# Two graph layers on 96 nodes: W at the end of the weight stream, and all of h in row form

## The chip, the cores and the metric

One core of a Trainium2 chip runs one launch. The metric is device microseconds (us) of that launch. The inputs are float32 in HBM, and 28 MB of weights of the first layer and 4 MB of the second are read once each.

## The reference

96 nodes with 1024 features go through two layers, each followed by a residual and a layer norm. The first is attention over the graph in 16 heads with seven 1024 x 1024 weight matrices: q, k and v each pass two of them, and the output one. The second is graph attention (GAT) with one weight W and an attention vector a of twice 1024:

```python
q = x @ wq.T + bq ; k = x @ wk.T + bk ; v = x @ wv.T + bv
q2 = q @ wiq.T + biq ; k2 = k @ wik.T + bik ; v2 = v @ wiv.T + biv      # split into 16 heads of 64
attn = softmax(q2 @ k2.T * scale + mask)                                # mask from the 3168 edges
x = layernorm(x + (attn @ v2) @ wo.T + bo)

h = x @ W
al, ar = h @ a[:1024], h @ a[1024:]
e = exp(-leaky_relu(al[src] + ar[dst], 0.1))                            # one for each edge
h_prime = segment_sum(e * h[dst], src) / (segment_sum(e, src) + EPS)
x = layernorm(x + elu(h_prime))
```

The kernel keeps the graph as dense 96 x 96 matrices: `countT`, how often an edge stands in the list, and `absentT`, which marks pairs without an edge. With them, e is a 96 x 96 matrix, `attention`, and h_prime is attention by h.

## The kernel before

Each engine has its own list of instructions, written out by hand (`@block.sync`, `gpsimd`, `scalar`, `vector`, `tensor`), and semaphores hold them together. A list runs strictly in its order, so a wait holds up all that stands behind it.

**The stream.** The seven matrices come in 28 tiles of 256 rows (1 MB; `STREAM`, tiles `T_WQ` = 0, `T_WK` = 4, `T_WIQ` = 8, `T_WIK` = 12, `T_WV` = 16, `T_WIV` = 20, `T_WO` = 24) into six slots of `raw`. A tile is four bands of 32 partitions; SP's queue loads the even bands (L326 to L330), ACT's queue the odd ones (`load`, L315; `LOADS_AT` on L77 says behind which evacuation of ACT each stands, two to three tiles ahead at least). `load_bands` (L285) waits until DVE has read tile n - 6 out of the slot. The four 256-column quarters of W (`load_gat_w`, L308, 1 MB each) follow tiles 14, 15, 16 and 17 (`GAT_W_AFTER`, L67).

**DVE** transposes each tile from `raw` into `wt` in two halves (`transpose_tile`, L605; the instruction is L621), and between the tiles does what else the list says: key comparisons after tiles 6 to 9 (`compare_keys`, L632), a's spread into rows after tiles 13 and 14 (L759), the edges' counts and the mask after tile 15 (`read_edges`, `build_mask`), and the masked scores with their maxima after tiles 18 to 21 (`mask_scores`, L674 and L679).

**PE** multiplies tiles 0 to 19 in column form (`column_products`, L884, matmul L899): the weight is the stationary operand, 64 columns at a time, in two halves of the array. ACT evacuates each (`evacuate`, L474). The edge counts come after tile 12 (L949, L952), the 32 instructions of the scores after tile 17 (L959 to L968), bank by bank. Tiles 20 to 23 (wiv) are multiplied in row form (`row_products`, L904, matmul L913). Then probabilities are transposed (L1011), heads are mixed (`mix_heads`, L976), the mix is divided on DVE (`divide_mix`) and transposed (L984), and the output projection follows (`project`, L989, matmul L999), with a stationary operand of 128 columns. `residual_1` (L729) adds bias and x and gives yT.

**Attention's vector.** POOL multiplies W by a, 14 of 16 products of 128 x 1024 (L431), ACT adds each of them up along the rows (`add_up`, L494), DVE does the other two (`products_with_a`, L699), and POOL adds W's first 384 columns up over k (`wsum`, L433 to L435). So `wa`, W by a, stands beside W as two more columns, and yT by those columns gives the logits without h.

**The second layer** (PE from L1074). yT is multiplied by `wa` and by the first 384 columns of W (`graph_products`, L1044), y is transposed for the statistics (L1082), the mean's part is subtracted as a product of its own (`subtract_mean`, L1052), and the logits are spread over a 96 x 96 matrix (L1091). DVE forms the leaky sums (L816 to L819), ACT the exponentials (L580), DVE `attention` (L822). Only the first 384 columns go as attention by h (L1109); for the other 640, `sum_neighbours` (L1061) multiplies x1 by attention first, ACT copies that (L588), and `summed_products` (L1070) multiplies it by W. ACT's `elu_parts` reads each of the four pieces (L574, L576), DVE adds the residual (`residual_2`, L837 and L840) and the statistics of each (L686), and the last layer norm ends the kernel: L689, L690, POOL's power (L443), two stores.

```python
        PIECES = (slice(0, 3 * P), slice(3 * P, 5 * P), slice(5 * P, 7 * P), slice(7 * P, F))
```

## Time and profile before

| | |
|---|---|
| time, two runs | 148.21 and 149.28 us, median 148.75 us |
| time of the profiled execution | 148.03 us |
| its span, first to last instruction | 146.2 us |
| PE busy | 124.2 us (85%) |
| DVE busy | 104.0 us (71%) |
| POOL, ACT busy | 76.9 us, 53.4 us |
| DMA | 34.75 MB, mean 238 GB/s |

Times in rows are microseconds from the start of the span. PE is TensorE's matmuls, PEld its weight loads, DVE is VectorE, ACT ScalarE, POOL GpSimd, SP SyncE; a q behind a name is the engine's sequencer with its DMA issues. A float32 matmul shows as two instructions. The end of a matmul is modelled, and the last of a group drains beyond the next one's start. PEclk is the granted TensorE clock as a share of 2.4 GHz. "idle before" is the engine's idle time ahead of a group, with what ended most of it.

### The profile page before, as it was taken

The numbers are of one execution on the slowest core, as the hardware profiler recorded it, in microseconds if no ns is written. First come the engines' busy times: TensorE is split into PE (matmuls) and PEld (weight loads), VectorE is DVE, ScalarE is ACT, GpSimd is POOL, SyncE is SP. The second block draws the span as 40 slices with busy tenths as digits, with TensorE's granted clock in tenths as the row PEclk, the third lists the DMA queues.
The fourth block names the chain that finished last, engine by engine and source line by source line (L and its number), as shares of the span: only waits on it lengthen the run. The fifth ranks groups of instructions, "written<-read, shape, count | busy, mean of one in ns | idle before, by whom it ended". The sixth has DMA issues, their size and how long they took to land.

```text
span 146.2 us, 4217 instructions
## 1 busy us (share of the span) xinstructions
PE 124.2 (85%) x1750; PEld 111.1 (76%) x1750; DVE 104.0 (71%) x205; ACT 53.4 (37%) x158; POOL 76.9 (53%) x76
## 2 busy tenths in 40 slices
PE   5867969979856999998399849999999999999920
PEld 5856859858756999997399847778899998877810
DVE  0446766899999998856427999998899025855462
ACT  3202121078827202022101389994864300153210
POOL 6998698999003900000055078899999993100010
PEclk9999999999999999999959999999999999999998
DMA  5999999999999999999999999999200000000003
GB/s 135 264 291 322 343 352 346 349 351 348 350 349 350 347 351 348 351 351 347 350 349 349 350 347 350 349 321 294 86 2 0 0 4 0 0 0 0 4 0 108
DMA packets 36180, 34.75 MB, mean 238 GB/s; under 512 B 2984, under 2 KB 35952, under 8 KB 36160
## 3 DMA queue, kind: packets, MB, share of 16 engines
q1 hardware_dynamic: 17920, 17.37, 38.5%
q10 hardware_dynamic: 17696, 16.98, 37.6%
q8 instruction: 14, 0.23, 0.7%
q0 software_dynamic: 544, 0.12, 0.5%
q14 instruction: 6, 0.05, 0.1%
HBM read 34.06 MB, written 0.39 MB: 236 GB/s over the span
## 4 chain that ended last, share of the span: by engine, by line
PE 25%; DMA 24%; DVE 23%; issue 18%; ACTq 6%; ACT 1%; POOLq 0%; POOL 0%; DVEq 0%
DVE wt L621 16%; PE misc L999 10%; PE wide L913 10%; DMA raw<-in_L_gnn_wk 9%; DMA raw<-in_L_gnn_wv 9%; DMA raw<-in_L_gnn_wq 6%; DVE scratch L632 4%; ACTq L313 2%; ACTq L305 2%; PE acc L976 2%; ACTq L298 1%; PE acc L1044 1%; PE misc L1011 1%; DVE small L686 1%; DVE probs L674 1%
## 5 line engine op out<-in xcount | busy, mean ns | idle before, releaser
L621 DVE STREAM_TRANSPOSE wt<-raw 128x1024 f32<-128x1024 f32 x56 | 65.9, 1220 | 16.9 <-DMA raw<-in_L_gnn_wq 7.0
L431 POOL TENSOR_TENSOR wa_prod<-gat_w_sb,gat_a_all 128x1024 f32<-128x1024 f32 x14 | 32.2, 2322 | 31.7 <-DMA gat_w_sb<-in_L_gnn_W 23.9
L899 PE MATMUL acc<-xT,wt 128*64 128x96 f32 x768 | 37.2, 255 | 8.5 <-DVE wt L621 6.9
L899 PEld LDWEIGHTS acc<-xT,wt 128*64 128x64 f32 x768 | 34.2, 142 | 12.1 <-issue 6.1
L499 ACT ACTIVATE wa_prod<-wa_prod 128x1024 f32<-128x1024 f32 x14 | 14.7, 1053 | 9.3 <-POOL wa_prod L431 6.5
L913 PE MATMUL wide<-wt,vT 128*96 128x256 f32 x64 | 14.5, 380 | 1.9 <-DVE wt L621 1.9
L999 PE MATMUL misc<-qT,wt 128*128 128x96 f32 x128 | 14.9, 276 | 0.0
L999 PEld LDWEIGHTS misc<-qT,wt 128*128 128x128 f32 x128 | 14.7, 192 | 0.1
L899 PE MATMUL acc<-qT,wt 128*64 128x96 f32 x256 | 11.2, 247 | 3.3 <-DVE wt L621 2.1
L913 PEld LDWEIGHTS wide<-wt,vT 128*96 128x96 f32 x64 | 10.1, 163 | 5.0 <-issue 2.0
L899 PEld LDWEIGHTS acc<-qT,wt 128*64 128x64 f32 x256 | 10.7, 137 | 3.8 <-issue 1.7
L899 PE MATMUL acc<-kT,wt 128*64 128x96 f32 x256 | 11.6, 247 | 0.1
L443 POOL TENSOR_TENSOR small<-small 96x1 f32<-96x1 f32 x2 | 1.1, 564 | 19.4 <-DVE small L690 19.4
L899 PEld LDWEIGHTS acc<-kT,wt 128*64 128x64 f32 x256 | 10.8, 137 | 0.7 <-issue 0.5
L505 ACT ACTIVATE apart<-node_ids,edge_cols 128x96 f32<-128x96 f32 x25 | 7.2, 363 | 9.4 <-issue 9.4
L632 DVE SCALAR_TENSOR_TENSOR scratch<-misc,edge_cols,later 128x128 f32<-128x128 f32 x25 | 7.0, 346 | 0.0
L734 DVE SCALAR_TENSOR_TENSOR vT<-misc,biasT,xT 128x96 f32<-128x96 f32 x8 | 2.0, 312 | 6.5 <-PE misc L999 6.5
L415 POOL TENSOR_SCALAR probs<-probs 128x2400 bf16<-128x2400 bf16 x1 | 6.3, 6298 | 0.1
L490 ACT ACTIVATE probs<-probs,small 96x96 f32<-96x96 f32 x16 | 5.8, 366 | 0.4 <-issue 0.4
L435 POOL TENSOR_TENSOR wsum<-wsum,gat_w_sb 128x384 f32<-128x384 f32 x6 | 5.6, 930 | 0.5
L1044 PE MATMUL acc<-gat_w_sb,vT 128*96 128x256 f32 (+1 forms) x32 | 5.8, 328 | 0.0
L837 DVE SCALAR_TENSOR_TENSOR probs<-late,x_nodes 96x256 f32<-96x256 f32 (+2 forms) x4 | 1.7, 421 | 5.6 <-ACT late L574 5.6
(170 smaller groups left out, 163.6 us busy)
## 6 DMA issues: line engine op xcount, KB each, us to landing
raw<-in_L_gnn_wk SPq DMA_DIRECT2D x8, 256.0 KB, 12.2
raw<-in_L_gnn_wk ACTq DMA_DIRECT2D x8, 256.0 KB, 12.9
raw<-in_L_gnn_wiq SPq DMA_DIRECT2D x8, 256.0 KB, 11.6
raw<-in_L_gnn_wiq ACTq DMA_DIRECT2D x8, 256.0 KB, 12.3
raw<-in_L_gnn_wik SPq DMA_DIRECT2D x8, 256.0 KB, 11.1
raw<-in_L_gnn_wik ACTq DMA_DIRECT2D x8, 256.0 KB, 11.3
gat_w_sb<-in_L_gnn_W SPq DMA_DIRECT2D x8, 256.0 KB, 12.1
gat_w_sb<-in_L_gnn_W ACTq DMA_DIRECT2D x8, 256.0 KB, 12.6
```

What stands on the lines that cost most here:

```text
L415: nc.gpsimd.tensor_scalar(src_hot, src_hot, 0.0, None, ALU.is_equal).then_inc(src_hot_ready, 1)
L431: nc.gpsimd.tensor_tensor(wa_prod[:, turn % 2, :], w_cols[:, k, :], gat_a_all[:, side, :], ALU.mult).then_inc(wa_prod_ready, 1)
L435: ins = nc.gpsimd.tensor_tensor(wsum[:, :], wsum[:, :], w_cols[:, k, 0:3 * P], ALU.add)
L490: nc.scalar.activation(probs[:, hh, :], probs[:, hh, :], ACT.Exp, bias=col(NMAX + 4 * b + slot_of(hh)), accum_out=col(ROWSUM + place_of(hh ...
L499: nc.scalar.activation(wa_prod[:, turn % 2, :], wa_prod[:, turn % 2, :], ACT.Copy, accum_out=wa[:, k, side:side + 1]).then_inc(wa_ready, 1)
L505: last = nc.scalar.activation(apart[:, j, :], node_ids[:, :], ACT.Square, scale=-1.0, bias=edge_cols[:, 1, DG * g + j:DG * g + j + 1])
L621: nc.vector.transpose(o, i).then_inc(wt_ready, 1)
L632: last = nc.vector.scalar_tensor_tensor(out=junk[0:EP, at + j * EP:at + (j + 1) * EP], in0=misc[g % 4][0:EP, j * EP:(j + 1) * EP], scalar= ...
L899: last = nc.tensor.matmul(acc[turn % 2][c:c + PE_COLS, j * N:(j + 1) * N], wt[:, slot, at:at + PE_COLS], rhs[:, k, :], start=(k == 0), sto ...
L913: last = nc.tensor.matmul(wide[t // 2][0:N, (t % 2) * TR:(t % 2 + 1) * TR], vT[:, k, :], wt[:, slot, k * TR:(k + 1) * TR], start=(i == 0), ...
L999: last = nc.tensor.matmul(misc[2 + t // 2][:, i * N:(i + 1) * N], wt[:, tile % NWT, at:at + P], oT[:, k, :], start=(i == 0 and k == 0), st ...
L1044: last = nc.tensor.matmul(acc[part][0:N, 0:cols.stop - cols.start], yT[:, k, :], gat_w_sb[:, k, cols], start=(k == 0), stop=(k == KC - 1))
```

## The change

- **Stream.** W is loaded behind all 28 tiles: by SP directly behind tile 27, by ACT with its first quarter after the first evacuation of transposed probabilities and the other three after the second half of v2. ACT issues the odd bands of tile t + 5 always behind the evacuation of tile t (`LEAD`), and those of tiles 25 to 27 between the exponentials; tile 5's no longer stand ahead of the bias.
- **No W by a.** The products of POOL, ACT and DVE with a, `wsum`, `subtract_mean`, the two extra columns and `sum_neighbours` are gone. The spread of a into rows stands on DVE behind tile 27 and ahead of the second `divide_mix`.
- **Scores** are multiplied after tile 16 instead of 17, even and odd heads in turn; DVE masks after tiles 17 to 20.
- **Projection** in column form with 64 columns, one place in PSUM for each tile, and `residual_1` for each tile.
- **Mean.** PE sums yT with a 128 x 128 matrix of 1/1024 (`add_mean`), DVE subtracts the mean (`centre`).
- **h** is made whole, four pieces of yc by W in row form; ACT copies each, scaled by 1/std, and DVE takes its two dots with a. PE adds `absentT`, al and ar in one bank (`add_logits`); then leaky, exponential, attention, and attention by h for all four pieces.
- POOL's iota for `chunk_exp` moves ahead of its DMAs, and DVE's shift of it ahead of tile 0.

The core of the diff:

```diff
-    GAT_W_AFTER = (14, 15, 16, 17)
-    LOADS_AT = {0: (6,), 1: (7,), 2: (8,), 3: (9, 10), 4: (11,), 5: (12,), 6: (13,), 7: (14,), 9: (15,), 10: (16,),
-                12: (17,), 13: (18,), 14: (19,), 15: (20,), 16: (21, 22), 17: (23,), 18: (24,)}
+    SCORES_AT = 16
+    LEAD = 5
...
+        W_QUARTERS = (2, 3, 4, 4)
...
             for tile in range(HALVED_LOADS, TILES):
-                load(sp, tile, EVEN_BANDS)
+                load_bands(sp, tile, EVEN_BANDS)
+            for g in range(4):
+                load_gat_w(sp, g, EVEN_BANDS)
...
+            link(nc.gpsimd.memset(mean_weight[:, :], 1.0 / F))
...
-            for turn, (k, side) in enumerate(POOL_SIDES):
-                ...
-                nc.gpsimd.tensor_tensor(wa_prod[:, turn % 2, :], w_cols[:, k, :], gat_a_all[:, side, :], ALU.mult
-                                        ).then_inc(wa_prod_ready, 1)
-            link(nc.gpsimd.tensor_tensor(wsum[:, :], w_cols[:, 0, 0:3 * P], w_cols[:, 1, 0:3 * P], ALU.add))
...
-            for tile in range(3, NRAW):
-                load(act, tile, ODD_BANDS)
+            for tile in range(3, 5):
+                load_bands(act, tile, ODD_BANDS)
...
-                for later_tile in LOADS_AT.get(tile, ()):
-                    load(act, later_tile, ODD_BANDS)
+                load_bands(act, tile + LEAD, ODD_BANDS)
...
+            for i, b in enumerate(BANK_ORDER):
+                exps(b)
+                if i > 0:
+                    load_bands(act, T_WO + i, ODD_BANDS)
+            evacuate_v2(0)
             evacuate_probsT((0, 2))
+            load_gat_w(act, 0, ODD_BANDS)
             evacuate_probsT((1, 3))
             evacuate_v2(1)
+            for g in range(1, 4):
+                load_gat_w(act, g, ODD_BANDS)
...
+            act.wait_ge(rstd_ready, 1)
+            for piece, cols in enumerate(PIECES):
+                act.wait_ge(h_psum, piece + 1)
+                nc.scalar.activation(h[:, cols], h_banks[piece][0:N, 0:width(piece)], ACT.Copy,
+                                     scale=col(RSTD)).then_inc(h_ready, 1)
             act.wait_ge(gexp_in, 1)
...
+            def centre(half):
+                nc.vector.tensor_tensor(ycT[:, 4 * half:4 * half + 4, :], yT[:, 4 * half:4 * half + 4, :],
+                                        mean_bank[:, 0:N].rearrange("p (c n) -> p c n", c=1).to_broadcast([P, 4, N]),
+                                        ALU.subtract).then_inc(centred_ready, 1)
...
+            for side in range(2):
+                dve.wait_ge(gat_a_cols_ready, 1)
+                nc.vector.transpose(gat_a_all[:, side, :].rearrange("p (m r) -> p m r", r=32),
+                ...
             divide_mix(1)
-            products_with_a((6, 7))
             evacuate_oT(1)
...
+            for piece, cols in enumerate(PIECES):
+                dve.wait_ge(h_ready, piece + 1)
+                for side in range(2):
+                    if piece or side:
+                        dve.wait_ge(dots_ready, 2 * piece + side)
+                    nc.vector.scalar_tensor_tensor(
+                        out=junk[0:N, 0:width(piece)], in0=h[:, cols], scalar=1.0, in1=gat_a_all[0:N, side, cols],
+                        op0=ALU.mult, op1=ALU.mult, accum_out=col(DOTS + 2 * piece + side)).then_inc(dots_ready, 1)
+            dve.wait_ge(logits_psum, 1)
+            link(nc.vector.tensor_copy(z_sum[:, :], logit_bank[0:N, 0:N]))
+            nc.vector.scalar_tensor_tensor(out=z_leaky[:, :], in0=logit_bank[0:N, 0:N], scalar=0.1,
+                                           in1=z_sum[:, :], op0=ALU.mult, op1=ALU.max).then_inc(gexp_in, 1)
...
-                if tile == 17:
+                if tile == SCORES_AT:
...
+                    for even, odd in (BANK_ORDER[0:2], BANK_ORDER[2:4]):
+                        for slot in range(4):
+                            for b in (even, odd):
...
+                        for c in range(0, P, PE_COLS):
+                            w = k * TR + j * P + c
+                            last = nc.tensor.matmul(bank[c:c + PE_COLS, at + j * N:at + (j + 1) * N],
+                                                    wt[:, tile % NWT, w:w + PE_COLS], oT[:, k, :],
...
+            for t in range(3):
                 project(t, 1, (0, 1))
+            project(3, 1, (0,))
+            add_mean((0, 1))
+            project(3, 1, (1,))
+            add_mean((2,))
+            transpose_y((0, 1))
+            add_mean((3,))
+            transpose_y((2, 3))
+            nc.tensor.matmul(logit_bank[0:N, 0:N], ident[0:N, 0:N], absentT[:, :], start=True, stop=False)
+            def add_logits(piece):
+                pe.wait_ge(dots_ready, 2 * piece + 1)
+                nc.tensor.matmul(logit_bank[0:N, 0:N], col(DOTS + 2 * piece).to_broadcast([N, N]), ident[0:N, 0:N],
+                                 start=False, stop=False)
+                pe.wait_ge(dots_ready, 2 * piece + 2)
+                return nc.tensor.matmul(logit_bank[0:N, 0:N], ident[0:N, 0:N],
+                                        col(DOTS + 2 * piece + 1).to_broadcast([N, N]),
+                                        start=False, stop=(piece == len(PIECES) - 1))
+            for piece, cols in enumerate(PIECES):
+                for g in range(W_QUARTERS[piece - 1] if piece else 0, W_QUARTERS[piece]):
+                    pe.wait_ge(gat_w_in[g], 64)
+                for k in range(KC):
+                    if piece == 0 and k % 4 == 0:
+                        pe.wait_ge(centred_ready, k // 4 + 1)
+                    last = nc.tensor.matmul(h_banks[piece][0:N, 0:width(piece)], ycT[:, k, :], w_cols[:, k, cols],
+                                            start=(k == 0), stop=(k == KC - 1))
+                last.then_inc(h_psum, 1)
+                if piece >= 2:
+                    add_logits(piece - 2)
+            add_logits(2)
+            add_logits(3).then_inc(logits_psum, 1)
...
+            for piece, cols in enumerate(PIECES):
+                nc.tensor.matmul(z_banks[piece][0:N, 0:width(piece)], attention[:, :], h[:, cols],
+                                 start=True, stop=True).then_inc(agg_psum, 1)
```

## Rows read from the trace of the kernel before

**Rows 1.** The page: granted clock in tenths and GB/s over 40 slices; one group of instructions.

```profile
PEclk9999999999999999999959999999999999999998
...
GB/s 135 264 291 322 343 352 346 349 351 348 350 349 350 347 351 348 351 351 347 350 349 349 350 347 350 349 321 294 86 2 0 0 4 0 0 0 0 4 0 108
...
L632 DVE SCALAR_TENSOR_TENSOR scratch<-misc,edge_cols,later 128x128 f32<-128x128 f32 x25 | 7.0, 346 | 0.0
```

**Rows 2.** Chain that ended last, by time: start us, us, what.

```profile
64.28 13.50 DMA raw<-in_L_gnn_wv
...
112.60 8.14 PE misc L999 x72
120.74 1.73 PE acc L1044 x8
```

**Rows 3.** DVE's timeline: start us, us, engine line op out<-in xcount [idle before <-releaser].

```profile
65.80 2.36 DVE L621 STREAM_TRANSPOSE wt<-raw 128x1024 f32<-128x1024 f32 x2
71.47 2.37 DVE L621 STREAM_TRANSPOSE wt<-raw 128x1024 f32<-128x1024 f32 x2 [3.31 <-DMA raw<-in_L_gnn_wv]
...
77.81 2.37 DVE L621 STREAM_TRANSPOSE wt<-raw 128x1024 f32<-128x1024 f32 x2 [3.67 <-DMA raw<-in_L_gnn_wv]
80.10 0.71 DVE L674 SCALAR_TENSOR_TENSOR probs<-misc,mask 96x96 f32<-96x96 f32 x4
...
83.60 0.71 DVE L674 SCALAR_TENSOR_TENSOR probs<-misc,mask 96x96 f32<-96x96 f32 x4
```

**Rows 4.** PE's timeline, tile 9 to the first row products.

```profile
43.30 2.86 PE L899 MATMUL acc<-qT,wt 128*64 128x96 f32 x64 [1.56 <-DVE wt L621]
...
55.82 2.23 PE L952 MATMUL wide<-late,probs 128*96 128x192 bf16 x25
57.98 5.78 PE L899 MATMUL acc<-kT,wt 128*64 128x96 f32 x128
...
77.30 2.18 PE L965 MATMUL misc<-k2T,q2T 64*96 64x96 f32 x32
...
87.42 7.12 PE L913 MATMUL wide<-wt,vT 128*96 128x256 f32 x32 [1.88 <-DVE wt L621]
```

**Rows 5.** Windows: stretch, us, busy us of each engine (instructions), PEclk, DMA, GB/s.

```profile
40.00:50.00 10.00, 7.24 (x171) 6.89 (x168) 10.00 (x25) 4.25 (x13) 3.69 (x3) 1.00 1.10 349
...
72.00:74.00 2.00, 1.14 (x21) 1.18 (x23) 2.00 (x4) 0.57 (x2) 0.00 (x0) 0.85 1.10 352
74.00:76.00 2.00, 2.00 (x30) 2.00 (x28) 0.14 (x1) 0.00 (x0) 1.09 (x1) 0.50 1.10 350
```

**Rows 6.** DMA issues: KB each, median us to landing; W's all, wo's issued after 95.

```profile
gat_w_sb<-in_L_gnn_W ACTq DMA_DIRECT2D x8, 256.0 KB, 12.6
...
raw<-in_L_gnn_wo ACTq DMA_DIRECT2D x2, 256.0 KB, 9.0
```

**Rows 7.** Timeline of all engines in the tail.

```profile
126.18 0.37 PE L1091 MATMUL misc<-ident,small 96*96 96x96 f32 x2
...
128.32 0.33 PE L1103 MATMUL misc<-ones,attention 96*96 96x1 f32 x2 [0.22 <-DVE attention L822]
...
130.35 0.81 PE L1109 MATMUL wide<-late,attention 96*96 96x384 f32 x2
...
131.26 0.58 ACT L574 ACTIVATE late<-wide,small 96x384 f32<-96x384 f32 x1 [0.22 <-PE wide L1109]
...
131.94 0.56 DVE L837 SCALAR_TENSOR_TENSOR probs<-late,x_nodes 96x384 f32<-96x384 f32 x1 [1.97 <-ACT late L574]
...
133.12 0.68 DVE L686 BATCH_NORM_STATS2 small<-probs 96x6 f32<-96x128 f32 x3
...
134.45 5.36 PE L1070 MATMUL misc<-gat_w_sb,kT 128*96 128x256 f32 x32
...
140.25 0.29 DVE L837 SCALAR_TENSOR_TENSOR probs<-late,x_nodes 96x128 f32<-96x128 f32 x1 [0.24 <-ACT late L574]
...
141.22 0.37 DVE L689 BATCH_NORM_AGGREGATE small<-small 96x2 f32<-96x48 f32 x1
```

More of the change, by code:

```diff
@@ L53, in build @@
     PE_COLS = 64
-    POOL_TURNS = 14
-    POOL_SIDES = [(k, side) for k in range(6) for side in range(2)] + [(6, 1), (7, 1)]
     NEG = -1.0e30
@@ L176, in build @@
         x1 = x_nodes
[L177 to L178 removed]
+        ycT = kT
         h = v2
@@ L1065, in summed_products @@
-            def summed_products(piece):
-                for k in range(KC):
-                    if piece == 1 and k % 4 == 0:
-                        pe.wait_ge(sums_ready, k // 4 + 1)
-                    last = nc.tensor.matmul(z_banks[piece][0:N, 0:width(piece)], sumsT[:, k, :],
-                                            w_cols[:, k, PIECES[piece]], start=(k == 0), stop=(k == KC - 1))
-                last.then_inc(agg_psum, 1)
-            for g in range(4):
-                pe.wait_ge(gat_w_in[g], 64)
@@ L1097, in _, with add_mean @@
-            graph_products(1, (6, 3, 7))
-            pe.wait_ge(mean_rows_ready, 1)
-            pe.wait_ge(wsum_ready, 1)
-            subtract_mean(0)
-            subtract_mean(1)
+            def add_mean(ts):
+                for t in ts:
+                    pe.wait_ge(yT_ready, 2 * max(t + 1, 2))
+                    for j in range(2):
+                        last = nc.tensor.matmul(mean_bank[:, 0:N], mean_weight[:, :], yT[:, 4 * j + t, :],
+                                                start=(t == 0 and j == 0), stop=(t == TPM - 1 and j == 1))
+                if ts[-1] == TPM - 1:
+                    last.then_inc(mean_psum, 1)
```

277 lines of the change are left out of this document (71 added, 206 removed).

## The prediction

> **What bounds the kernel now.** I read the page first: DMA moves some 350 GB/s from the fifth slice to about two thirds of the span and nearly nothing after it, and TensorE's granted clock dips in one slice only [rows 1]. So there are two halves: one in which weights stream in, and a tail of some 43 us without traffic. Then the chain of waits, in order of time [rows 2]: it stands on a DMA of wv for 13.50 us from 64.28, and from 87.42 on it is PE almost without a break. The next matmuls after the output projection start at 120.74. Then the timelines of DVE and PE. DVE starts the halves of tile 17 at 71.47 and of tile 18 at 77.81, after 3.31 and 3.67 us without work until their DMA landed; from then on tile and mask alternate every 3.50 us (80.10 to 83.60) [rows 3]. PE runs tiles 9 to 16 with few gaps and reaches wiv, the first row products, at 87.42 [rows 4]. The four 1 MB quarters of W lie in the stream between tiles 14 and 18: tile 17 to tile 18 took 6.34 us of stream, two tiles' worth. That is the wait the change can remove. The end of the kernel is a PE tail, and behind it DVE's residual and statistics.
>
> **The start and middle, tile 0 to tile 20.** The early edits (iota sooner, one more memset on POOL of some 0.2 us, tile 5's odd bands issued after tile 0's evacuation) lie under DMA or DVE work: DVE compares keys and transposes without a pause from 28.6 to 53.5, 10.00 of 10 us in the window that I show [rows 5], and nothing in that changes. I take 0; if the cover is gone, it is the 0.2 us. I carry the schedule on from PE's tile 9 at 43.30. A column tile costs 2.86 us (5.78 for the two from 57.98, with the drain of the last) [rows 4]. ACT no longer issues W before the fifth dst group, so q2T is evacuated in time and tile 10 follows at once. Tiles 9 to 12: 43.3 + 4 x 2.86 = 54.7. Edges 2.3: 57.0. Tiles 13, 14, the small transpose and tiles 15, 16: 4 x 2.86 + 0.2: 68.7. Are their weights there? Without W in the stream a tile lands every 3.0 us (1.05 MB at 350 GB/s, the DMA's rate for most of its time [rows 1]), so tile 16 lands near 58.6 and tile 19 near 67.7. DVE takes tile 14 at 53.5 without the gat_a spread, tile 15 at 55.8, reads edges and builds the mask (before, done at 65.8, after a wait for the exponentials [rows 3]) by 61.6, and is through tile 17 and the count at 66.5. There it waits for scores. These start after tile 16 at 68.7 instead of after tile 17; all 32 instructions took 2.18 us with their drain [rows 4], and the first pair of banks is ready after half, at 69.8. Then three times mask and tile at 3.50: tile 20 is ready at 80.3. PE meanwhile does the scores, 17, 18 and 19 until 79.4. Row products so start at 80.5 instead of 87.42: -6.9 us. The bounds: if the pace of landings binds, -3; if the first scores come at once, -7.9.
>
> Within a bank the 64-row score matmuls had a pitch of 2.18/32, less the drain 0.066 us [rows 4]; the new order alternates the two row halves and two banks. No row shows that order; it costs between the same 0.066 and half of it. I keep 0.066. By the Trainium skill (TensorEngine Tiling (Array Packing), Key Properties) tiles of different rows run in parallel, up to twice as fast; the first mask would then come some 0.5 us sooner, which no row here shows.
>
> **Loads on ACT.** Odd bands of tile t+5 are now issued behind the evacuation of tile t, where before some stood two tiles further ahead. Behind these issues on ACT stand the dst groups, exponentials and evacuations. Least lead by my times: tile 15, issued 49.7, wanted by DVE at 55.8. Landings of this queue took 12.6 us where it was full, and 9.0 where it held only two tiles' halves near the end [rows 6]; a landing so goes with what is queued ahead on that queue, at 3 us for each tile. With one tile ahead I take 6 us: just in time, and PE has 4 us in hand at tile 15. Bounds: 0 and, at 12.6 for each, the slow rival below. The Trainium skill says (DMA: Bandwidth & Descriptors, Queues, rings and completion order) that each DMA engine goes round the queues that have work, a packet at a time; by that SP's longer queue doesn't hold ACT's up. By that rule rival B would have no chance; the two landings agree with it, but do not prove it, since SP's queue was short too at the end.
>
> Odd bands of W's last three quarters are issued only after the second v2 evacuation, at 98.3. At 12.6 they land at 111, six issues of half a microsecond and 1.5 MB behind each other perhaps at 114; h wants the second quarter at 114.3 and the others later. Cost 0, at most 3.
>
> **Row products to the end of the projection.** Four row tiles at 3.5, mix 1.4 each, probs transposes: I keep the pace of before, so the first projection starts at 97.7 (before 104.7). There 64 instructions of the column form (2.86 per tile) replace 32 of 0.113 (8.14 us for 72 [rows 2]), 3.6 per tile: 4 x 0.76 = -3.0 in all. The gat_a spreads, two transposes of 1.2, now stand in front of the second mix division; DVE ends tile 27 at 101.2 and them at 103.6, PE wants the result at 104.0: +0.4. Eight mean products cost 16 instructions x 0.113 = +1.8, half of it inside the projection. Last projection product: 112.15 instead of 120.74. With 0.4 and 0.9 against the 3.0 this is 1.7 more than the 6.9. Bounds: the split form has run with a left operand that waits for DVE each tile, so -1.7 may be nothing at the pace of 0.113, or -2.2 if the spreads fit into DVE's waits.
>
> **The tail**, from 112.15. Mean products and y transposes to 113.5, centring on DVE (384 columns took it 0.56 [rows 7]) lets h start at 114.3: +2.1. The whole product by W, 1024 columns: 384 columns of it took 5.36 with the last drain, so 5.2, and all 13.9. The same work was there before, but 640 columns of it ran after attention, with residual and statistics beside it. The first two logit pairs add 0.35 ahead of the last piece: 128.5. Then all is serial: ACT's copy 0.5, two dots of 0.35 to 0.4 (L632's 128 columns with sum took 0.346 [rows 1]), PE: last logit product at 129.9. From such a product to attention on PE it was 126.18 to 128.32, 2.14; with one DVE operation fewer 1.8: 131.7. Degree 0.15; z's first piece of 384 to ACT 0.91 (130.35 to 131.26): 132.8. ACT to DVE 0.7: 133.5. DVE's residual then sets the pace, since PE gives all of z in 1.8 us and ACT in 3: 1.86 for 384 columns (131.94 to 133.80), 0.97 for 128 (140.25 to 141.22), 1.4 between, so 5.6: 139.1. The end behind it is unchanged, 146.2 - 141.22 = 5.0: 144.1 [rows 7]. From 120.74 to 141.22 it was 20.5, now 112.15 to 139.1 is 27.0: +6.5.
>
> **Sum.** 146.2 - 6.9 - 1.7 + 6.5 = 144.1, 2.1 us less in the span. The profiled execution took 148.03, so 145.9; the median of the two shown is 148.75, 0.7 above it, and carried over that is 146.6. Two of my bounds lean down (scores by 0.5, mask sooner), so I say 146.2.
>
> **PE's clock.** It fell to half, 0.50, at 74 to 76, behind two microseconds in which PE was busy for 1.14 [rows 5]. The new tail leaves PE only small logit products between 128.5 and 131.7. If it falls there, the first z piece (two instructions, 0.33 each at full clock) costs 0.7 more; the rest hides behind DVE. I take none of it, and keep 0.7 for the range. The skill's page TensorE: Matmul & The Clock Gate (What's actually happening) has it that an idle array is throttled to half; by it this would be 146.9.
>
> **Rivals.**
> A, no gain left (chance 0.17): the serial tail is longer than the sum of its rows. Each of some ten handovers from h to z costs 0.2 more, and the clock falls: +2.7, 148.9. For it: none of the new waits has run in this order. Against: handovers are in the rows that I used.
> B, slower (0.08): ACT's later issues starve DVE. If landing takes 13 us after every issue, the loop is: PE's tile 2.86, evacuation 0.6, landing 13, half a transpose and handover 1.3, 17.8 for five tiles, 3.55 per tile instead of 2.86. Row products then start near 85 and tiles 22 to 27 land late as well; of 8.6 us gained in the stream 6 are gone: 152.2. It decides from a landing of some 11 us on with one tile ahead. For it: most landings of that queue are over 10. Against: 9.0 where its queue was short.
> C, more (0.15): scores at double rate, projection and mask without any gap, dots and copies overlapping: -2.7, 143.5.
> My forecast has 0.60, its own range 144.4 to 148.0.
>
> **Chances.** About 2% can be told apart here, that is, 145.8 and 151.7. Below 145.8: 0.26 of the forecast's 0.60 and 0.14 of C's: 0.40. Above 151.7: B's 0.06 and 0.01 of the others: 0.07. Between: 0.53. Range 143.4 to 149.4.
>
> **What would show it.** Right: the DVE waits for wv gone; first row product near 80.5; last projection near 112; h products without a gap from 114.3 to 128.5; a PE hole of 3 us, then z; DVE without waits in the last 5.6 us. Wrong: DVE waiting for odd bands of tiles 13 to 19 (B), h waiting for W, over 5 us from the end of h to the first z read by ACT (A), or granted clock below 1 behind 128.

## The result, and the profile after

The kernel after the change took 158.29 us (median of 11 runs, 151.2 to 164.27), the kernel before beside it 148.97. The forecast was 146.2; the change makes the kernel slower, not some 2.5 us faster. The 11 runs fall into two groups, five of 151.2 to 153.2 and six of 158.3 to 164.3. Every ratio here and below compares only the faster runs of a kernel, those within 1.5% of its fastest, with those of the kernel before beside it; here these are the lower group, and the ratio is 1.020 (1.016 to 1.025). What parts the groups is one of the findings. The profiled execution took 159.26 with a span of 157.5, so it is one of the upper group.

The page of the kernel after: granted clock and GB/s over 40 slices.

```profile
PEclk9999997899999999999779999999999999999985
...
GB/s 133 282 305 329 346 348 348 291 205 280 347 330 268 256 314 319 308 291 264 269 297 210 233 237 231 347 348 343 209 218 181 37 0 0 0 0 4 0 0 102
```

Against [rows 1], the DMA's rate no longer stays near 350: from the fifth slice on it is between 205 and 300 in fifteen of them, and the traffic ends in the 32nd slice (up to 126 us) instead of the 29th (106 us), with the same bytes of weights.

PE's timeline of the kernel after, from tile 8 to the end (start us, us, engine line op out<-in xcount [idle before <-releaser]).

```profile
46.31 5.55 PE L829 MATMUL acc<-qT,wt 128*64 128x96 f32 x127 [0.27 <-issue]
53.67 3.69 PE L829 MATMUL acc<-qT,wt 128*64 128x96 f32 x84 [1.81 <-issue]
...
60.90 1.07 PE L829 MATMUL acc<-kT,wt 128*64 128x96 f32 x21 [1.78 <-issue]
61.90 0.28 PE L879 MATMUL wide<-diag_code,ident_bf 96*96 96x192 bf16 x1
...
75.80 3.40 PE L829 MATMUL acc<-xT,wt 128*64 128x96 f32 x50 [2.18 <-issue]
79.12 2.15 PE L897 MATMUL misc<-k2T,q2T 64*96 64x96 f32 x32
...
91.56 7.12 PE L843 MATMUL wide<-wt,vT 128*96 128x256 f32 x32 [1.86 <-DVE wt L567]
...
110.06 1.54 PE L933 MATMUL misc<-qT,wt 128*64 128x96 f32 x32
...
124.09 0.91 PE L976 MATMUL misc<-vT,mean_weight 128*128 128x96 f32 x7 [1.29 <-issue]
...
128.10 8.83 PE L1017 MATMUL misc<-w_cols,kT 128*96 128x384 f32 x32 [0.20 <-DVE kT L679]
```

These rows answer to [rows 4]. First row product 91.56, forecast 80.5, before 87.42. What is new is the releaser "issue": PE stands 0.3 to 2.2 us at a time with nothing to wait for that the profile shows, in the middle of a tile, where its data have long been there. Between two such stands lie 127 instruction pairs, a weight load and a matmul each (x127), or a sum that comes to it: the 84 and 43 from 53.67 to 60.90. From 60.90 to 75.80 it is twice 127.

The beginning, DVE and POOL: the kernel after, then the kernel before.

```profile
17.51 1.25 DVE L567 STREAM_TRANSPOSE wt<-raw 128x1024 f32<-128x1024 f32 x1 [1.70 <-DMA raw<-in_L_gnn_wq]
...
18.38 5.52 POOL L384 TENSOR_TENSOR edge_room<-keys_bf,own_place 64x3200 bf16<-64x3200 bf16 x1
...
18.68 5.24 DVE L693 SCALAR_TENSOR_TENSOR etw_a<-etw_all 96x4 f32<-96x4 f32 x1
...
23.84 1.23 DVE L567 STREAM_TRANSPOSE wt<-raw 128x1024 f32<-128x1024 f32 x1
```

```profile
17.58 0.18 DVE L749 SCALAR_TENSOR_TENSOR etw_a<-etw_all 96x4 f32<-96x4 f32 x1
17.69 0.17 DVE L754 TENSOR_SCALAR chunk_scale_i<-chunk_exp 128x25 int32<-128x25 int32 x1
...
18.18 5.52 POOL L396 TENSOR_TENSOR wa_prod<-keys_bf,own_place 64x3200 bf16<-64x3200 bf16 x1
...
19.66 2.37 DVE L621 STREAM_TRANSPOSE wt<-raw 128x1024 f32<-128x1024 f32 x2 [1.80 <-DMA raw<-in_L_gnn_wq]
```

The same instruction on 96 x 4 numbers took 0.18 us where it started 0.6 ahead of POOL's long one, and 5.24, to POOL's end, where it started 0.3 behind it. Tile 3 was transposed 4.2 us later. The change touches neither instruction; tile 2's second half had come 1.1 us later (17.51 for 16.41).

The tail of the kernel after, all engines: it answers to [rows 7].

```profile
144.60 0.28 ACT L535 ACTIVATE z_exp<-z_leaky 96x96 f32<-96x96 f32 x1 [1.74 <-DVE z_leaky L755]
...
145.22 0.33 PE L1027 MATMUL acc<-ones,attention 96*96 96x1 f32 x2 [1.24 <-DVE attention L758]
...
146.38 0.58 ACT L524 ACTIVATE late<-wide,small 96x384 f32<-96x384 f32 x1 [1.50 <-PE wide L1030]
...
152.37 0.37 DVE L635 BATCH_NORM_AGGREGATE small<-small 96x2 f32<-96x48 f32 x1
```

From the first product of h (128.10) to the end (157.5) it is 29.4 us; forecast 114.3 to 144.1, 29.8.

**A ledger by stages**, from PE's timeline of each profiled execution: the start of the edge counts, of the row products, of the projection and of h. The names are those of the experiments below. The last column has the time of the profiled execution and the median of the kernel's runs.

| | to edges | to row products | to projection | to h | to end | span | profiled; median |
|---|---|---|---|---|---|---|---|
| forecast | 54.7 | 25.8 | 17.2 | 16.6 | 29.8 | 144.1 | none; 146.2 |
| after | 61.9 | 29.7 | 18.5 | 18.0 | 29.4 | 157.5 | 159.26; 158.29 |
| e1_sign_late | 56.4 | 29.6 | 19.1 | 18.0 | 29.5 | 152.7 | 154.41; 154.41 |
| e2_lead6 | 56.1 | 29.7 | 17.0 | 23.0 | 29.4 | 155.2 | 156.95; 151.77 |
| f1_shift | 59.1 | 30.3 | 18.7 | 16.6 | 30.3 | 155.0 | 156.71; 156.85 |
| f2_no_stream | 54.8 | 25.3 | 17.0 | 16.6 | 30.3 | 144.0 | 145.72; 145.66 |
| g1_w_in_stream | 55.3 | 32.9 | 17.0 | 16.6 | 29.4 | 151.2 | 152.99; 153.18 |
| f5_w_sooner | 55.9 | 29.3 | 19.0 | 17.7 | 29.4 | 151.3 | 153.08; 150.82 |
| f3_wide_project | 55.7 | 27.5 | 16.9 | 19.2 | 29.8 | 149.1 | 150.90; 151.03 |
| g3_both | 55.8 | 28.7 | 18.3 | 19.2 | 29.5 | 151.5 | 153.30; 152.95 |
| g4_fewer_pairs | 55.7 | 28.0 | 18.8 | 16.6 | 29.8 | 148.9 | 150.63; 150.30 |

The last stage is within 0.5 us of the forecast everywhere. The profiled executions of e2 and f5 lie 5.2 and 2.3 us above their kernels' medians, so their stages may be longer than is usual for these kernels; f3 has e2's list up to the row products, and g3 has f5's. The 13.4 us between forecast and profile are 7.2 before the edges, 3.9 up to the row products, 1.3 and 1.4 in the two after them, and 0.4 given back.

### The profile page after: what moved, and what is told of

Same layout as the page of the kernel before. It is cut to its first block, busy times and chain, and to the rows that moved or that the text cites. A ratio compares the mean times of both kernels' runs of the same rounds, so it can differ in the third digit from the quotient of the medians.

```text
span 157.5 us, 4421 instructions
## 1 busy us (share of the span) xinstructions
PE 124.1 (79%) x1876; PEld 108.6 (69%) x1876; DVE 107.9 (68%) x211; ACT 38.6 (24%) x129; POOL 38.5 (24%) x56
## 4 chain that ended last, share of the span: by engine, by line
PE 50%; issue 24%; DMA 14%; DVE 6%; ACT 2%; ACTq 1%; POOL 1%; POOLq 0%; DVEq 0%
PE acc L829 32%; DMA raw<-in_L_gnn_wo 8%; DMA raw<-in_L_gnn_wq 6%; PE misc L933 5%; PE misc L788 2%; DVE wt L567 2%; PE acc L933 2%; PE misc L976 1%; PE misc L897 1%; PE wide L882 1%; PE misc L854 1%; PE wide L843 1%; DVE etw_a L693 1%; PE acc L909 1%; DVE small L632 1%
## 5 line engine op out<-in xcount | busy, mean ns | idle before, releaser
L829 PE MATMUL acc<-xT,wt 128*64 128x96 f32 x768 | 37.9, 258 | 11.8 <-DVE wt L567 8.4
L829 PEld LDWEIGHTS acc<-xT,wt 128*64 128x64 f32 x768 | 35.2, 145 | 14.6 <-issue 9.9
L1017 PE MATMUL misc<-w_cols,kT 128*96 128x384 f32 (+1 forms) x32 | 8.8, 434 | 0.2 <-DVE kT L679 0.2
L749 DVE SCALAR_TENSOR_TENSOR scratch<-late,gat_a_all 96x256 f32<-96x256 f32 (+2 forms) x8 | 3.4, 421 | 7.8 <-ACT late L532 7.7
L933 PE MATMUL misc<-qT,wt 128*64 128x96 f32 x192 | 8.6, 248 | 0.0
L933 PEld LDWEIGHTS misc<-qT,wt 128*64 128x64 f32 x192 | 8.0, 137 | 0.5 <-issue 0.4
L1017 PEld LDWEIGHTS misc<-w_cols,kT 128*96 128x96 f32 x32 | 5.1, 163 | 3.6 <-issue 2.9
L532 ACT ACTIVATE late<-misc,small 96x384 f32<-96x384 f32 (+1 forms) x2 | 1.0, 522 | 25.6 <-PE misc L1017 25.6
L620 DVE SCALAR_TENSOR_TENSOR probs<-misc,mask 96x96 f32<-96x96 f32 x16 | 2.9, 234 | 5.5 <-PE misc L897 5.5
L453 ACT ACTIVATE vT<-acc,biasT 128x96 f32<-128x96 f32 x8 | 2.3, 336 | 14.4 <-PE acc L829 14.4
```

The costliest lines, as they stand in the source:

```text
L620: last = nc.vector.scalar_tensor_tensor(out=probs[:, hh, :], in0=misc[b][0:N, s * N:(s + 1) * N], scalar=SCALE, in1=mask[:, :], op0=ALU.mu ...
L749: nc.vector.scalar_tensor_tensor(out=junk[0:N, 0:width(piece)], in0=h[:, cols], scalar=1.0, in1=gat_a_all[0:N, side, cols], op0=ALU.mult, ...
L829: last = nc.tensor.matmul(acc[turn % 2][c:c + PE_COLS, j * N:(j + 1) * N], wt[:, slot, at:at + PE_COLS], rhs[:, k, :], start=(k == 0), sto ...
L933: last = nc.tensor.matmul(bank[c:c + PE_COLS, at + j * N:at + (j + 1) * N], wt[:, tile % NWT, w:w + PE_COLS], oT[:, k, :], start=(at == 0 ...
L1017: last = nc.tensor.matmul(h_banks[piece][0:N, 0:width(piece)], ycT[:, k, :], w_cols[:, k, cols], start=(k == 0), stop=(k == KC - 1))
```

## The experiments

**e1_sign_late: the small instruction out of POOL's way.** In the kernel after it goes behind tile 12 (its reader on ACT stands there):

```diff
                 if tile == 2:
-                    dve.wait_ge(etw_in, 16)
-                    nc.vector.scalar_tensor_tensor(out=etw_a[:, :], in0=etw_all[:, :], scalar=-1.0,
...
                     dve.wait_ge(xT_ready, 2)
+                if tile == 12:
+                    dve.wait_ge(etw_in, 16)
+                    nc.vector.scalar_tensor_tensor(out=etw_a[:, :], in0=etw_all[:, :], scalar=-1.0,
```

> The changed kernel, with one DVE instruction of 96 x 4 elements (minus the absolute value of the edge types' weights, two operands in SBUF) moved from behind tile 2 to behind tile 12. In the profile of the changed kernel it took 5.24 us, during POOL's product of 5.52 us that began at 18.38; before it took 0.18 at 17.58, ahead of POOL's at 18.18. Theory (it waits for POOL's long instruction when it comes behind it, and which comes first is a race): no execution above 153.5 us, all between 150.5 and 153. Rival (the spread of 151 to 164 has another source, landings or the clock): some executions at 158 or more as before the move. In both the lower ones stay near 151.5.

Measured: 154.41 us (5 runs, 151.77 to 155.06), ratio 1.019 (1.011 to 1.027) from the two lowest. No run of 158 or more is left, here or in the 44 runs of the kernels below that keep both this edit and the loads, and the edges come at 56.4 instead of 61.9: the upper group was this collision. Three of the five runs lie above the theory's 153.5, and the ratio is no better than that of the kernel after: the collision explains the upper group, but not why the lower one is slower than the kernel before.

**e3_before_collide and e4_before_apart: the same collision made in the kernel before**, by a wait for PE's transposed edges that holds DVE until POOL's long instruction runs; in e4 the small instruction is then taken out behind tile 12 as a control.

```diff
                 if tile == 2:
+                    dve.wait_ge(edge_psum, 1)
```

> The kernel before, with one wait ahead of the same small instruction, for PE's edge transposes (near 19.9 us), so that it always comes behind the start of POOL's long product. Theory: the instruction lasts until POOL's ends near 23.7, some 3.8 us, tile 3 starts 4 us late, and the kernel takes 1.5 to 4 us more, 150.5 to 153. Rival (nothing in it waits for POOL): 0.2 us for the instruction, total within 0.5 us of before.

> The same wait in the kernel before, but the small instruction itself stands behind tile 12. It tells the wait from the instruction: within 0.5 us of before by the theory; if the wait itself costs what e3 shows, it shows here too.

e3: 151.73 us, ratio 1.015 (1.008 to 1.023), in its theory's range; the instruction took 3.86 us. e4: 151.98, ratio 1.014 (1.005 to 1.023), not within 0.5 us of before. So e4 is no control, and the timeline of DVE and POOL in e4 says why.

```profile
18.65 5.52 POOL L396 TENSOR_TENSOR wa_prod<-keys_bf,own_place 64x3200 bf16<-64x3200 bf16 x1
...
20.38 3.82 DVE L751 TENSOR_SCALAR chunk_scale_i<-chunk_exp 128x25 int32<-128x25 int32 x1 [2.24 <-PE misc L882]
```

With the first instruction gone the next one, a shift of 128 x 25 integers with one input, stood behind POOL instead. That instruction takes 0.17 us alone. In both kernels DVE also waited 2.2 us for PE ahead of it, so the 2 us that each lost are the price of that wait and of the collision together. By the Trainium skill (SBUF — State Buffer, SBUF: two separate sides) VectorE and GpSimd share a pair of ports by an exclusive lock, held for the whole instruction by whichever comes first; VectorE needs it with two SBUF inputs or in a fast two-port mode. e3 and the kernel after agree with it (3.86 and 5.24 us to POOL's end), and e4 fits if the shift ran in such a mode, which no run here shows.

**g2_before_clear: the control done properly.** In the kernel before both instructions are kept away from POOL's: iota and shift ahead of tile 0, the other behind tile 12.

```diff
+            dve.wait_ge(chunk_exp_ready, 1)
+            nc.vector.tensor_single_scalar(chunk_scale_i[:, :], chunk_exp[:, :], MANTISSA,
+                                           op=ALU.logical_shift_left).then_inc(chunk_scale_ready, 1)
             transpose_tile(0)
```

> The kernel before, with the iota and the shift for the chunk scales put ahead of tile 0's transposes (as the change has them) and the small instruction of the edge type weights behind tile 12, so that no DVE instruction of either kind stands near POOL's 5.5 us instruction at 18.4. It is the control that e4_before_apart was not. Theory (a DVE instruction caught behind POOL's costs the kernel before its runs of 151 to 153): all runs within 148.3 to 150.3, DVE's tile 3 at 19.7 or sooner, ratio 0.990 to 1.002. Rival (the spread of the kernel before has another cause): its runs spread from 148.5 to 153 as those of the kernel before beside it.

11 runs, 148.25 to 150.03, median 148.84; the kernel before beside it 148.27 to 152.28, median 149.1. Ratio 1.000 (0.996 to 1.003). DVE's tile 3 starts at 19.66, as in the kernel before. By the ratio, moving the two instructions is worth nothing where the race is won. The kernel before had 2 runs of 15 above 151 here, so that g2 has none in 11 could be chance; beside g4 it had 7 of 16, at 151.4 to 153.1 us and a mean granted clock of 0.964 to 0.969, near e3's four (150.4 to 152.5, 0.963 to 0.965). That the kernel before loses this race now and then fits, but no trace shows it; the kernel after loses it in six runs of eleven.

**e2_lead6: ACT's loads one tile further ahead**, on top of e1 (`LEAD = 6` instead of 5, with the first and last issues to match). It tests rival B, DVE starved by ACT's later issues.

> As the one above, and ACT issues the odd bands one tile earlier (tile t + 6 behind the evacuation of tile t, tile 5's ahead of the bias as before the change). Theory (ACT's late issues hold the stream, since a landing takes 9 us even with a short queue): 2.5 to 5 us less than the one above, 146.5 to 149, DVE's waits for iq, ik and v tiles gone and the first row product some 3 us earlier. Rival (the six slots are the limit, since W no longer fills the stream while DVE compares keys, or PE is): within 0.7 us of the one above.

Before it, the DMA issues of the kernel after in 62 to 66 us:

```profile
raw<-in_L_gnn_wv ACTq DMA_DIRECT2D x2, 256.0 KB, 8.8
```

8.8 us with little ahead on its own queue, where I had taken 6. In e1 DVE still waited 2.49 us for tile 14, 1.59 for tile 23 and 1.11 for tile 24. In e2 these waits are gone and the stage to the projection takes 17.0 instead of 19.1 us. But the stage to the row products is no shorter (29.7), and the median is 151.77 (5 runs, 150.81 to 156.95), ratio 1.015 (1.009 to 1.022). The theory's 146.5 to 149 is missed, and between the ratios of e1 and e2 lies 0.4%, less than their intervals. So rival B was there, with 2.1 us in a stage, and it isn't the main cause. PE's timeline of e2, in place of it:

```profile
70.01 4.02 PE L830 MATMUL acc<-xT,wt 128*64 128x96 f32 x50 [2.18 <-issue]
...
84.49 1.05 PE L830 MATMUL acc<-xT,wt 128*64 128x96 f32 x20 [1.36 <-issue]
...
119.22 1.60 PE L977 MATMUL misc<-vT,mean_weight 128*128 128x96 f32 x7 [3.43 <-issue]
```

Windows of e2 around the first and the last (stretch, us, busy us of each engine, granted clock, DMA share, GB/s):

```profile
68.00:70.00 2.00, 0.00 (x0) 0.00 (x0) 0.00 (x0) 0.00 (x0) 0.00 (x0) 1.00 1.09 345
70.00:72.00 2.00, 1.99 (x26) 2.00 (x28) 0.00 (x0) 0.00 (x0) 0.00 (x0) 0.53 1.11 342
...
120.00:122.00 2.00, 2.00 (x20) 1.83 (x19) 0.00 (x0) 0.00 (x0) 0.00 (x0) 0.50 0.03 8
```

A stand can cost twice: here the granted clock was 0.53 behind it, and the 50 pairs from 70.01 took 4.02 us, which elsewhere (f5 below) take 2.36. The stand of 3.43 us is that of an execution of 156.95 us; whether the other four runs had it, no trace shows.

**f1_shift: are the stands at fixed places in PE's list?** Theory: PE's instructions themselves come from HBM in blocks (the page counts 15 packets, 0.25 MB, on an instruction queue), and a block of 127 pairs lasts PE 5.5 us of column work while the next takes longer to come beside the weights. The test takes 16 pairs out of the warm-up at the very start of e2, so that every later boundary must fall 16 pairs further on.

```diff
-    WARM_UP = (8, 4)
+    WARM_UP = (4, 0)
```

> e2_lead6 with eight warm-up matmuls fewer at its start (16 PE pairs of weight load and matmul). In e2_lead6 PE stood still four times without waiting for any engine: with 21 pairs of tile 12 left (1.05 us), 50 of tile 16 (2.18), 20 of tile 19 (1.36), and behind one pair of the mean products (3.43). These lie 254, 254 and a multiple of 127 pairs apart. Theory (PE's instructions arrive by DMA in blocks, queue q8, and PE runs dry at a block's end): every gap moves by exactly 16 pairs in the program: 5 left of tile 12, 34 of tile 16, 4 of tile 19, and the last falls 16 pairs into what follows the first mean pair. Rival (they hang on what is computed there: a semaphore, a bank, the clock): they stay at 21, 50, 20 and at the mean products.

PE's timeline of f1:

```profile
73.03 1.70 PE L830 MATMUL acc<-xT,wt 128*64 128x96 f32 x34 [0.24 <-issue]
...
80.45 5.50 PE L830 MATMUL acc<-xT,wt 128*64 128x96 f32 x127 [1.49 <-issue]
89.03 0.39 PE L830 MATMUL acc<-xT,wt 128*64 128x96 f32 x4 [3.09 <-issue]
```

x50 became x34 and x20 became x4: 16 pairs each; tile 12's 21 became 5. The stands belong to PE's list and not to a tile, a buffer or a wait. At the mean products f1 has no stand, so for the fourth one the theory's place wasn't seen. The time got worse (156.85 us, two runs, ratio 1.052): 3.0 us are there before the edges, where f1 stands 1.49 and 2.05 us and e2 1.05. What the shorter warm-up itself cost wasn't tried. From boundary to boundary it was 7.4 and 8.6 us here (73.03, 80.45, 89.03) with 5.5 of work in the last.

**f2_no_stream: the forecast without traffic.** e1 with the loads of tiles 6 to 27 left out (22 MB; DVE takes what lies in the slots). It leaves out that part of the reading of the weights, and the output isn't the reference's.

> e1_sign_late without the loads of tiles 6 to 27: their transposes and products run on what lies in the slots, so all work of PE, DVE and ACT is there and only 22 MB of traffic is not. Theory (the standstills are instruction blocks that come late because weights fill the DMA engines): from tile 9 on no standstill of PE above 0.3 us without an engine to wait for; the first row product near 80, which is where my forecast had it, and the span near 144 to 146. Rival (the standstills are PE's own, with or without traffic): they stay, 1.3, 2.2 and 1.1 us, and the span is 148 or more even without loads.

145.66 us (two runs), span 144.0, and PE's timeline:

```profile
80.09 7.12 PE L843 MATMUL wide<-wt,vT 128*96 128x256 f32 x32 [1.88 <-DVE wt L566]
...
97.07 1.54 PE L933 MATMUL misc<-qT,wt 128*64 128x96 f32 x32
...
113.69 8.82 PE L1017 MATMUL misc<-w_cols,kT 128*96 128x384 f32 x32 [0.20 <-DVE kT L678]
```

Forecast 80.5, 97.7, 114.3, span 144.1. The sum over the engines was right within 0.6 us in every stage. All of the error is what engines and traffic do to each other. The run takes away late landings and late blocks together, so it doesn't part these two; f1 and e2 do.

**The packets themselves.** The traces also hold the instruction queue, q8, with packets of 16 KB. Their starts, asked for in windows of 0.1 us, lie so against PE's blocks (the stands fall on pair 475 of PE's list and every 127th from there on; all times in us; in the kernel before and in f2, where PE hardly stands, its times are by that count):

| | PE begins a block | the next block's packet starts | PE begins the next |
|---|---|---|---|
| before | 54.7 | 58.9 | 61.6 |
| after | 53.7 | 58.2 | 60.9 |
| f3_wide_project | 75.7 | 79.4 | 82.1 |
| f5_w_sooner | 75.9 | 81.2 | 84.2 |
| f1_shift | 80.5 | 86.3 | 89.0 |
| f2_no_stream | 60.5 | 60.7 | 66.0 |

In f2, from 40 us on, the packet starts within 0.3 us of PE's beginning the block ahead of it. In the other rows, beside the weights, it starts 3.7 to 5.9 us later than that, and PE goes on 2.7 to 2.9 us after the packet's start. The packet itself takes 0.9 to 1.4 us with and without traffic. So a block isn't slow to cross, it is late to start, and that sets the 6.4 to 8.6 us. The kernel before ran on this edge: its packets started 2.5 to 2.7 us ahead of PE's block ends at 54.7, 61.6 and 68.1, so they came just in time.

**g1_w_in_stream: the price of "W last" alone.** e2 with W's quarters back behind tiles 14 to 17 on both queues.

```diff
+                if 14 <= tile < 18:
+                    load_gat_w(sp, tile - 14, EVEN_BANDS)
```

> The kernel of e2_lead6 with the four quarters of W put back between tiles 14 and 18, on both queues; everything else as in e2_lead6 (profile: first row product of PE 85.83, first projection 102.81, median 151.77). It prices the one edit that gives the change its name. Theory (PE's blocks of instructions hold it back while weights stream, so the place of W in the stream is worth little): first row product 86 to 88.5, DVE waits again for tile 18, the stand behind the last projection for W's late quarters is gone, median 150.5 to 153. Rival (the forecast: W in the stream costs two tiles' worth, 6.3 us of stream, of which some 4 or more reach PE): first row product 90 to 92, median 155 to 157.

153.18 us, ratio 1.029 (1.024 to 1.034). PE's timeline of g1:

```profile
58.72 2.86 PE L829 MATMUL acc<-kT,wt 128*64 128x96 f32 x64 [1.05 <-ACT q2T L453]
64.41 4.51 PE L829 MATMUL acc<-kT,wt 128*64 128x96 f32 x64 [2.83 <-ACT k2T L453]
...
80.00 2.86 PE L829 MATMUL acc<-xT,wt 128*64 128x96 f32 x64 [1.05 <-DVE wt L566]
83.50 2.04 PE L829 MATMUL acc<-xT,wt 128*64 128x96 f32 x44 [0.63 <-DVE wt L566]
86.63 1.05 PE L829 MATMUL acc<-xT,wt 128*64 128x96 f32 x20 [1.10 <-issue]
88.23 7.12 PE L843 MATMUL wide<-wt,vT 128*96 128x256 f32 x32 [0.55 <-DVE wt L566]
```

The stage to the row products is 3.2 us longer than in e2 (32.9 for 29.7) and 5.4 longer than in f3 (27.5), where the forecast had 5.9 for this stage (31.7 before, from PE's edge counts at 55.70 to 87.42, and 25.8). Between the ratios of g1 and e2 lies 1.4%, some 2 us. But the edit does more than its name: ACT issues each of W's quarters ahead of an evacuation, which held it for 2.9 to 3.5 us each time, and PE waited 3.9 us for ACT in two places, with a tile at half clock behind the second (4.51 us for 2.86). So 3.2 to 5.4 is the price of this placing of W, and not of the place in the stream alone. With W in the stream PE stands for ACT and DVE, and the blocks come meanwhile, with one stand of 1.10 left; with W out it stands for its instructions. The theory's place of the row products was met (88.23 of 86 to 88.5); its median was missed by 0.2, the rival's by 2.

**f5_w_sooner: W's odd quarters sooner.** e2 with ACT's issues of W ahead of the evacuations of v2 and the probabilities.

```diff
+            load_gat_w(act, 0, ODD_BANDS)
             evacuate_v2(0)
             evacuate_probsT((0, 2))
-            load_gat_w(act, 0, ODD_BANDS)
+            for g in range(1, 4):
+                load_gat_w(act, g, ODD_BANDS)
```

> e2_lead6 with ACT issuing W's odd bands sooner: the first quarter ahead of the first v2 evacuation, the others behind the first transposed probabilities, so that the traffic ends some 8 us earlier and before PE's mean products. Theory (a block that is fetched while weights stream comes late; without traffic it comes in time): the standstill of 3.43 us at the mean products shrinks below 1, and 1.5 to 4 us are gained on e2_lead6. Rival (ACT's queue pushes back, and the probabilities and v2 come late): no gain or up to 2 us slower, with PE waiting for ACT near 98 to 104.

150.82 us (11 runs, 149.15 to 153.75), ratio 1.006 (1.002 to 1.011). The block that e2 waited 3.43 us for at 119.22 costs f5 nothing; the one ahead of it, which e2 passed without a stand, costs 0.88 at 112.25. The theory's stand below 1 was met, its gain of 1.5 to 4 us wasn't: 0.95 between the medians, 0.9% between the ratios. The rival had a part too. ACT now stands on its queue with W's issues and evacuates the last transposed probabilities late, for which PE waited 0.25 us here and more in g3 and g4 below. h never waited for W in any profile: the 0 for that term holds.

**f3_wide_project and g3_both: the column form of the projection taken back**, on e2 and on f5 (`range(0, P, P)` and 128 columns in place of `PE_COLS`).

> e2_lead6 with the output projection in its old form, 128 columns of weights at a time, 128 PE pairs instead of 256. By my forecast the split is worth 3.0 us, so this is 2 to 3 slower than e2_lead6. If PE's instruction blocks set the pace in the projection too, one block fewer gives part of that back: within 1.5 us of e2_lead6.

> The kernel of e2_lead6 with both edits that helped or cost nothing: W's odd quarters issued sooner (f5_w_sooner, median 150.82) and the output projection in 128 columns (f3_wide_project, 151.03), which has 32 fewer PE instruction pairs, so a quarter of a block. Theory (PE's blocks end where they end whatever the projection does; the split's 3.0 us were in rows and not on the path, or were eaten by a block of instructions more): median 150.0 to 151.3, no better than 1 us below f5_w_sooner. Rival (the two gains add): 149.3 or less.

f3: 151.03 us (150.6 to 153.56), g3: 152.95 (152.3 to 154.41), ratios 1.012 and 1.028. The wide form has 128 pairs fewer (1748 for 1876), a whole block, and not 32 as the text for g3 has it. Against e2 the narrow form brought nothing, so f3's "2 to 3 slower" was missed; against f5 it brought 2.1 us by the medians. The ledger has the stage itself: to h it takes 19.2 us with the wide form, in both profiles, and 16.6 with the narrow one wherever no stand falls into it (f1, f2, g1, g4). The gain there is 2.6 us. In the profiled execution of e2 it was covered by the stand of 3.43 and the slow clock; why e2's other runs are no faster than f3's is not shown. Both expectations for g3 were wrong.

**g4_fewer_pairs: fewer instructions where blocks bind.** f5 with the column products of tiles 17 to 19 in 128 columns: 96 pairs fewer, though the tiles take 0.75 us longer each.

```diff
+                        cols = P if tile > SCORES_AT else PE_COLS
```

> The kernel of f5_w_sooner (median 150.82; first row product 85.16 in its profile, with stands of PE of 1.35, 1.01 and 2.77 for its own instructions between 67 and 85) with the column products of tiles 17 to 19 in 128 columns instead of two times 64: 96 instruction pairs of PE fewer, each of the rest some 0.113 long, 3.6 us a tile instead of 2.86. Theory (a block of 127 pairs has to last PE as long as the next one takes to come): the next boundary then falls in tile 18 or 19 instead of one pair into tile 18 and at the end of tile 19, and the block before it lasts over 8 us; no stand of over 0.5 us for instructions between 73 and 88, although PE's work there is 2.2 us longer; first row product 83.2 to 84.3; median 149.3 to 150.6. Rival (the stands come from something else in this part, the tiles or the end of a stage): PE's three tiles take 2.2 us more and the stands remain; first row product 86 to 87.5, median 152 or more.

PE's timelines of f5, then of g4:

```profile
68.97 2.36 PE L830 MATMUL acc<-xT,wt 128*64 128x96 f32 x50 [1.35 <-issue]
...
75.92 5.50 PE L830 MATMUL acc<-xT,wt 128*64 128x96 f32 x127 [1.01 <-issue]
84.18 1.05 PE L830 MATMUL acc<-xT,wt 128*64 128x96 f32 x20 [2.77 <-issue]
```

```profile
69.07 2.36 PE L831 MATMUL acc<-xT,wt 128*64 128x96 f32 x50 [1.63 <-issue]
71.36 1.60 PE L899 MATMUL misc<-k2T,q2T 64*96 64x96 f32 x32
72.89 10.96 PE L831 MATMUL acc<-xT,wt 128*128 128x96 f32 x96
83.69 6.64 PE L845 MATMUL wide<-wt,vT 128*96 128x256 f32 x30
...
102.51 1.54 PE L935 MATMUL misc<-qT,wt 128*64 128x96 f32 x32 [1.82 <-issue]
```

ACT and its queue ahead of that last stand, in g4:

```profile
93.43 8.07 ACTq L304 DMA_DIRECT2D w_cols<-in_L_gnn_W  x5
...
101.55 0.86 ACT L480 ACTIVATE late<-misc 96x384 f32<-96x384 f32 x2 [8.45 <-issue]
```

Three tiles in one piece and not a stand in them: the places are as the theory said. The row products come at 83.69 instead of 85.16 with 2.2 us more work, but that is no gain shown: g3 and f3, with the narrow tiles and stands of 0.7 to 1.9 us, have them at 84.49 and 83.22. The median is 150.30 (149.36 to 153.94), ratio 1.007 (1.003 to 1.011), the same as f5's. So fewer pairs took the stands away and cost nothing; they brought nothing either. The stand of 1.82 ahead of the projection isn't a block: the last packet of the instruction queue ahead of it started at 97.3, 5.2 us sooner, and PE's list waits there for all four copies of transposed probabilities (`probsT_ready`). ACT makes the last two at 101.55 to 102.41, behind 8.07 us of W's issues, and PE goes on at 102.51. It is f5's rival, as are the 1.25 us at this place in g3. The best versions found, f5 and g4, are still 0.6 to 0.7% slower than the kernel before.

## Why the prediction was wrong

- **The failed step is in the start and middle**: "Tiles 9 to 12: 43.3 + 4 x 2.86 = 54.7" and the same for the tiles up to 19. It took PE's pace between waits for its pace once the waits were gone, and it had no term for PE's own instructions. While weights stream, 127 pairs from one stand to the next took 6.4 to 8.6 us though PE works them off in 5.5. The kernel before already had its blocks only just in time, behind waits like the two rows under this list, and the change took these waits away. Without the collision the stage before the edges took 56.4 in e1 and 55.7 in f3 instead of 54.7, and the stage to the row products 29.6 and 27.5 instead of 25.8. Of the 6.9 us by which the row products were to come sooner (80.5 for 87.42), 1.4 (e1) to 4.2 (f3) were had.
- **"The early edits lie under DMA or DVE work, I take 0"** failed by 5.5 us where DVE loses the race against POOL (61.9 for 56.4 in the profiles), which it did in six of the eleven runs. I summed durations and never asked what each DVE instruction runs beside.
- **The landing on ACT's queue**: 8.8 us for 6. Worth 2.1 us in the stage to the projection (e1 against e2), and not told apart from 0 in the ratios of the whole. Rival B had the mechanism, with a smaller price than its 6.
- **Cost 0 for W's odd quarters**: h indeed never waited for them. Their price, 1 us between the medians of e2 and f5, is near what the runs can tell, and came by way of a block in e2; issued sooner, they hold up ACT and through it PE, by 0.25 to 1.82 us (f5, g3, g4).
- **Right**: the projection and its neighbours (16.6 us forecast from the first projection to h, 16.6 measured without a stand), with the split of the projection worth 2.6 for the 3.0 of the sum; the serial tail (29.8, measured 29.4 to 30.3; rival A's extra handovers aren't there); the whole sum where no weights stream (144.1, measured 144.0).
- **Clock**: the 0.7 kept for z came in f1 and f2, whose tails take 30.3 for 29.4 with z's first piece at half clock, and not in the kernel after; it didn't decide anything. Half clock behind PE's stands did more, 1.7 us for 50 pairs in e2.
- **The two-row scores**: I kept a pitch that made 2.18 us. At full clock 32 took 1.60 (g4's row), 0.6 sooner; row halves and banks alternate together there, so it isn't shown which of them does it. That is what the Trainium skill (TensorEngine Tiling (Array Packing), Key Properties and Theoretical Speedup) leads one to expect in direction, though far from twice.

PE in the kernel before, the waits that the change took away:

```profile
47.36 5.50 PE L899 MATMUL acc<-qT,wt 128*64 128x96 f32 x128 [1.20 <-ACT q2T L481]
...
72.86 4.51 PE L899 MATMUL acc<-xT,wt 128*64 128x96 f32 x64 [2.36 <-DVE wt L621]
```

What stays open: what holds a block's packet back for 3.7 to 5.9 us beside the weights, and why it started only at 116.6 ahead of the stand at 119.22 in e2, 6.8 us behind PE's last block begin; and the 3 to 4 us between runs of e1, f5 and g4, which the collision doesn't explain, since both instructions lie elsewhere. The lower group of the kernel after was never profiled, so its 5.4 to 7.3 us over the forecast span are put down to the stands by way of e1, e2 and f3.

## What to carry to other kernels

When a change removes a wait, ask what had been arriving behind it. Here it was PE's own instructions, and the 6.4 to 8.6 us between two of their blocks was a floor under any stretch of short matmuls beside the weights. There, fewer and longer instructions can cost nothing, though each tile's row says that they are slower (g4). Look also at what an engine's DMA issues hold up behind them: W's on ACT held PE up by 1.82 us in g4. And look at what a tiny VectorE instruction runs beside: one of 0.2 us next to a long GpSimd instruction can cost 5, and whether it does can hang on a DMA that lands a microsecond later.

## What the hardware showed unexpectedly

- PE's instruction supply: stands of 0.3 to 3.4 us at every 127th pair or a multiple of it, in traffic of some 200 to 350 GB/s or right behind it; in f2, with 3 GB/s from 40 to 80 us, none in that stretch. Beside the weights a block's packet starts 3.7 to 5.9 us after PE has begun the block before it (table above), in f2 at once. The Trainium skill (Runtime: NRT & Kernel Launch, Instruction fetch mechanics) describes the blocks of 256 instructions and calls their cost mostly hidden. The blocks agree, the hiding doesn't: the measurement decides.
- A one-input shift of 128 x 25 integers took 3.82 us beside POOL's instruction, 0.17 alone.
- DVE too showed an idle time by "issue" of 2.06 us ahead of a transpose at 96.36 in f5, and of 1.23 in e2. Whether that is its own block of instructions or a wait that the profile doesn't name wasn't tried.
